# Rebuilding the opening of a fused deformable-convolution and expert kernel

### What does this kernel compute?

```python
def reference(x, L0_conv_w_off, L0_conv_w_deform, L1_conv_Wr, L1_conv_We, L1_conv_Ws):
    # layer 0: an offset conv 3x3 gives 18 offsets a pixel; 9 taps x 4 corners are
    # gathered, weighted bilinearly and multiplied with w_deform
    offsets = _offset_conv(_gn(x), w_off)
    x = x + _deform_conv(_gn(x), offsets, w_deform)
    # layer 1: top-1 of 4 experts for each pixel, and a shared product
    probs = softmax(t @ Wr); gate = one_hot(argmax(probs))     # t: tokens of _gn(x)
    x = x + einsum(gate, t @ We) + t @ Ws
    return x
```

### What does the change do?

- The rims are written from one unit of the empty ring. That unit is zeroed first, and staging no longer waits for the rims.
- In the opening six buffers inside the ring take the table's chunks, one for each chunk of a strip, in place of two. Each has its own semaphore. Two chunks are turned beside each of the first three patches, in place of one beside each of five patches and one behind them.
- TensorE runs 24 transposes of the identity behind the group sums of image 0. ScalarE runs one Sqrt at its start.
- The residual strips 0 to 3 of image 0 are loaded on ScalarE's queue in step -2, in place of one at each strip of step 0.
- Image 1's strips 3 and 4 are loaded behind the last table writes of image 0. Their statistics, image 1's norm chain and the staging of its first strip go into the first strip of image 0's step; the offset rounds and chunks of image 1's first strip come later there (`FIRST_*_AT`).
- GpSimd's picks of the first patch go ahead of its wait for the table, and in image 0 each strip waits for its own offsets only.

```diff
+ZERO_UNIT = 5
+WARM_TURNS = 24
+EARLY_RESID = STRIPS - 1
+FIRST_PART_AT = [14, 18, 22, 26, 30]
+FIRST_ADD_AT = [16, 20, 24, 28, 33]
+FIRST_CHUNK_AT = [15, 19, 23, 27, 31, 32]
+LATE_STATS, LATE_BEFORE, LATE_SUMS, LATE_MIDDLE, LATE_AFTER, LATE_STAGE = 8, 8, 9, 9, 10, 11
+FIRST_CHUNKS = 2
...
+        def turned_buffer(q, c):
+            if q >= STRIPS:
+                return turned[:, c % 2, :, :]
+            half = CHUNK * CH
+            return corners[0:TROW, c // 2, half * (c % 2):half * (c % 2 + 1)].rearrange("p (i c) -> p i c", i=CHUNK)
...
-                zeros = strip[0:WIDE, 0, :, :].rearrange("p r c -> p (r c)")
+                zeros = corners[0:WIDE, ZERO_UNIT, :]
...
-                if step.only_table:
+                if step.only_table and not last:
                     if s > 0:
                         sp.wait_ge(staged, STAGE * (s + 1))
-                        for i in range(s - 1, STRIPS if last else s):
-                            load_x(step.refill, i)
+                        load_x(step.refill, s - 1)
...
+                if step.only_table and last:
+                    sp.wait_ge(staged, STAGE * STRIPS)
+                    for i in range(s - 1, STRIPS):
+                        load_x(step.refill, i)
...
+                    if s == 0 and j == 0:
+                        pool.wait_ge(rim_out, 16 * 4 * IMAGES)
+                        if step.sample == 0:
+                            for c in range(CHUNKS):
+                                pool.wait_ge(first_table_out[c], 16 * 2 * STRIPS)
...
+            nc.scalar.activation(turned[:, 0, 0, 0:1], zero[0:TROW, :], ACT.Sqrt)
...
+            def early_residual():
+                for r in range(EARLY_RESID):
+                    act.dma_start(x1[:, r, :, :, :].rearrange("p h r c -> p h (r c)"),
+                                  x[0, :, :, STRIP_PIX * r:STRIP_PIX * (r + 1)].rearrange("h p n -> p h n")
+                                  ).then_inc(resid_in, 16)
...
+                        if step.sample == 0 and first and l == LATE_AFTER:
+                            gn_take_root(chain_of[i - 1, "x"])
+                        if step.sample == 0 and first and LATE_STAGE <= l < LATE_STAGE + STAGE // 2:
+                            if l == LATE_STAGE:
+                                act.wait_ge(gn_dve, GN_OPS * (chain_of[i - 1, "x"] + 1))
+                                act.wait_ge(offs_done, STRIPS)
+                            stage(0, 2 * (l - LATE_STAGE), True)
+                            stage(0, 2 * (l - LATE_STAGE) + 1, True)
...
+                            if step.only_refill:
+                                for _ in range(WARM_TURNS):
+                                    nc.tensor.transpose(p_turn[:, 0:P], idn[:, :], idn[:, :])
...
+            def late_stats(i, step, l):
+                first_late, n = HALVES * STAT_PIECES // STRIPS * (STRIPS - 2), HALVES * STAT_PIECES // STRIPS * 2
+                if l < LATE_STATS:
+                    for m in range(n * l // LATE_STATS, n * (l + 1) // LATE_STATS):
+                        x_stat(step.table, first_late + m)
+                if l == LATE_BEFORE:
+                    dve.wait_ge(x_stats, HALVES * STAT_PIECES * (step.table + 1))
+                    gn_before(chain_of[i - 1, "x"], stat_x)
+                if l == LATE_MIDDLE:
+                    gn_middle(chain_of[i - 1, "x"], x_sums)
+                if l == LATE_AFTER:
+                    gn_after(chain_of[i - 1, "x"], scale_x, shift_x, True)
```

More of the change, by code:

```diff
@@ L114, in each_strip, with schedule @@
     body(STRIPS - 1, False, True)
+def schedule(step, first):
+    if step.sample == 0 and first:
+        return FIRST_PART_AT, FIRST_ADD_AT, FIRST_CHUNK_AT
+    return PART_AT, ADD_AT, CHUNK_AT
 def beside(slots, l):
@@ L242, in build @@
         table_copied = sem("table_copied")
+        first_table_out = [sem(f"first_table_out{i}") for i in range(CHUNKS)]
         table_out = [sem(f"table_out{i}") for i in range(2)]
@@ L268, in build @@
         ROUTE = 4
-        ZEROED = 7
+        ZEROED = 8
         CONSTS = 8
@@ L275, in build @@
             "scalar": [(val_ready, 1), (part_copied, 1), (table_copied, 1)],
+            "gpsimd": [(unit_free, RING)],
             "tensor": [(conv_done, 1), (mask_done, 1), (moe_done, 1)],
@@ L357, in strip_body @@
                         sp.wait_ge(out_stored, 16 * START + (q - STRIPS) * 16)
-                    sp.dma_start(x1[:, bass.ds(q % STRIP_RING, 1), :, :, :].rearrange("p o h r c -> p (o h) (r c)"),
-                                 x[step.sample, :, :, bass.ds(STRIP_PIX * s, STRIP_PIX)].rearrange("h p n -> p h n")
-                                 ).then_inc(resid_in, 16)
-                if step.only_table:
+                    if q >= EARLY_RESID:
+                        sp.dma_start(x1[:, bass.ds(q % STRIP_RING, 1), :, :, :].rearrange("p o h r c -> p (o h) (r c)"),
+                                     x[step.sample, :, :, bass.ds(STRIP_PIX * s, STRIP_PIX)].rearrange("h p n -> p h n")
+                                     ).then_inc(resid_in, 16)
+                if step.only_table and not last:
                     if s > 0:
                         sp.wait_ge(staged, STAGE * (s + 1))
-                        for i in range(s - 1, STRIPS if last else s):
-                            load_x(step.refill, i)
+                        load_x(step.refill, s - 1)
                 elif last and step.sample is not None and step.refill is not None:
@@ L379, in strip_body @@
                         f = (PATCH * s + RIM) * WIDE + TROW * CHUNK * c
-                        src = turned[:, c % 2, :, :]
+                        src = turned_buffer(STRIPS * step.table + s, c)
+                        written = first_table_out[c] if step.only_table else table_out[c % 2]
                         sp.dma_start(t[bass.ds(f, TROW * CHUNK), 0:CH].rearrange("(i p) c -> p i c", p=TROW),
-                                     src).then_inc(table_out[c % 2], 16)
+                                     src).then_inc(written, 16)
                         sp.dma_start(t[bass.ds(f - WIDE, TROW * CHUNK), CH:2 * CH].rearrange("(i p) c -> p i c", p=TROW),
-                                     src).then_inc(table_out[c % 2], 16)
+                                     src).then_inc(written, 16)
+                if step.only_table and last:
+                    sp.wait_ge(staged, STAGE * STRIPS)
+                    for i in range(s - 1, STRIPS):
+                        load_x(step.refill, i)
                 if step.expert is not None:
@@ L404, in _ @@
         def _(pool):
+            start(pool, "gpsimd")
+            nc.gpsimd.memset(corners[:, ZERO_UNIT, 0:2 * CH], 0.0).then_inc(zeroed, 1)
             nc.gpsimd.memset(strip[:, :, :, :], 0.0).then_inc(zeroed, 1)
@@ L411, in _ @@
             nc.gpsimd.memset(strip_odd, 0.0).then_inc(zeroed, 1)
-            nc.gpsimd.memset(corners[:, 0, 0:1], 0.0).then_inc(unit_free, RING)
-            pool.wait_ge(unit_free, RING)
             def strip_body(step, s, last):
                 q = STRIPS * step.sample + s
+                if step.sample == 0:
+                    pool.wait_ge(prepped, START + PREP * (s + 1))
                 for j in range(COLS):
@@ L435, in strip_body @@
                     pool.wait_ge(picked, PICKED * (g + 1))
+                    if s == 0 and j == 0:
+                        pool.wait_ge(rim_out, 16 * 4 * IMAGES)
+                        if step.sample == 0:
+                            for c in range(CHUNKS):
+                                pool.wait_ge(first_table_out[c], 16 * 2 * STRIPS)
+                        else:
+                            for half in range(2):
+                                pool.wait_ge(table_out[half], 16 * START + 16 * CHUNKS * STRIPS * step.sample)
                     for v in range(UNITS // COLS):
@@ L448, in _ @@
                 if step.sample is not None:
[L450 to L453, removed]
+                    if step.sample > 0:
+                        pool.wait_ge(prepped, START + PREP * STRIPS * (step.sample + 1))
                     each_strip(step, lambda s, first, last: strip_body(step, s, last))
@@ L527, in copy_chunk @@
                 act.wait_ge(table_turned, CHUNKS * q + c + 1)
-                act.wait_ge(table_out[c % 2], 16 * START + 16 * 2 * (CHUNKS // 2 * q + c // 2))
-                nc.scalar.activation(turned[:, c % 2, :, :], bank[0:TROW, :, :], ACT.Copy).then_inc(table_copied, 1)
+                if q >= STRIPS:
+                    act.wait_ge(table_out[c % 2], 16 * START + 16 * 2 * (CHUNKS // 2 * (q - STRIPS) + c // 2))
+                elif q > 0:
+                    act.wait_ge(first_table_out[c], 16 * 2 * q)
+                nc.scalar.activation(turned_buffer(q, c), bank[0:TROW, :, :], ACT.Copy).then_inc(table_copied, 1)
             def first_table_body(i, step, s, last):
@@ L536, in first_table_body @@
                     copy_part(g, part_banks[g % 2], part_bufs[g % 2])
```

(62 more changed lines are left out.)

### What does the profiler show before the change?

The page is one execution under the profiler, slowest core; times in us unless marked ns, Lnnn a source line. Parts: engine busy times, 40 slices in busy tenths (PEclk is TensorE's granted clock), DMA queues, the critical chain, the costliest instruction groups (busy, mean ns, idle before and its releaser), DMA issues. The chain is left out here.

```text
span 3364.2 us, 57589 instructions
## 1 busy us (share of the span) xinstructions
PE 3175.2 (94%) x19496; PEld 2641.9 (79%) x19496; DVE 2732.1 (81%) x6951; ACT 1682.8 (50%) x3249; POOL 1804.4 (54%) x2312
## 2 busy tenths in 40 slices
PE   5698898988999999999999999999999999999999
PEld 3476676766788888887788888888878888888888
DVE  3588888879788888888888888888889989999643
ACT  3455555555554555554455454555545555555211
POOL 0266666656455555554555555555556666666100
PEclk9899999999999999999999999999999999999999
DMA  7899999999899999999899999999999999999301
GB/s 257 268 388 379 389 373 375 397 391 360 283 328 347 327 345 337 340 343 355 317 312 347 324 360 314 357 321 346 324 331 351 361 359 345 365 352 361 119 32 47
DMA packets 338739, 1087.36 MB, mean 323 GB/s; under 512 B 36816, under 2 KB 91632, under 8 KB 338192
## 3 DMA queue, kind: packets, MB, share of 16 engines
q0 software_dynamic: 259200, 943.83, 76.7%
q1 hardware_dynamic: 79248, 139.86, 11.6%
HBM read 1000.23 MB, written 83.33 MB: 322 GB/s over the span
## 5 line engine op out<-in xcount | busy, mean ns | idle before, releaser
L442 POOL DMA_INDIRECT corners<-table,entry x1800 | 1692.9, 940 | 1165.2 <-PE p_turn L633 716.9
L885 DVE SCALAR_TENSOR_TENSOR p_blend<-corners,weight,p_blend 128x256 f32<-128x256 f32 x3600 | 1493.6, 483 | 385.8 <-ACT p_blend L472 379.4
L649 PE MATMUL p_acc<-val,wdef 128*128 128x256 f32 x7200 | 1726.4, 383 | 0.0
L649 PEld LDWEIGHTS p_acc<-val,wdef 128*128 128x128 f32 x7200 | 1315.2, 193 | 143.0
L481 ACT ACTIVATE val<-p_turn 128x512 f32<-128x512 f32 x900 | 535.7, 595 | 1208.9 <-PE p_turn L633 1161.6
L472 ACT ACTIVATE p_blend<-corners,small,weight 128x256 f32<-128x256 f32 x1800 | 958.4, 563 | 196.4 <-DMA corners<-table,entry 159.6
L885 DVE SCALAR_TENSOR_TENSOR corners<-corners,weight,p_blend 128x256 f32<-128x256 f32 x1800 | 780.0, 475 | 0.0
L633 PE MATMUL p_turn<-idn,corners 128*128 128x128 f32 x3600 | 577.1, 281 | 133.1 <-DVE corners L885 118.7
L633 PEld LDWEIGHTS p_turn<-idn,corners 128*128 128x128 f32 x3600 | 427.7, 144 | 279.4 <-issue 195.1
L769 PE MATMUL p_moe<-xm,wexp 128*128 128x256 f32 x1800 | 469.3, 384 | 0.0
L769 PEld LDWEIGHTS p_moe<-xm,wexp 128*128 128x128 f32 x1800 | 335.2, 191 | 53.8 <-issue 12.8
(11 more groups left out here) (102 smaller groups left out, 1439.2 us busy)
## 6 DMA issues: line engine op xcount, KB each, us to landing
table<-turned SPq DMA_DIRECT2D x240, 224.0 KB
corners<-table,entry POOLq DMA_INDIRECT x1800, 6.2
xin<-x_in_dram SPq DMA_DIRECT2D x20, 1280.0 KB, 10.7
x<-x_in_dram SPq DMA_DIRECT2D x20, 1280.0 KB, 10.4
out_dram<-x SPq DMA_DIRECT2D x20, 1280.0 KB, 9.4
wdef<-w_deform_dram SPq DMA_DIRECT2D x1, 2304.0 KB, 9.6
table<-strip SPq DMA_DIRECT2D x8, 168.0 KB
wexp<-w_expert_dram SPq DMA_DIRECT2D x1, 1024.0 KB, 10.5
```

Source lines behind the costliest of these rows:

```text
L442: nc.gpsimd.indirect_dma_start(corners[:, local % RING, :], None, tables[step.sample][:, :], bass.IndirectOffsetOnAxis(ap=entry[j][:, t, k ...
L649: mm = nc.tensor.matmul(p_acc[g % 2][:, PIX * m:PIX * (m + 1)], wdef[:, HALVES * k + h, P * m:P * (m + 1)], val[:, l % 2, h, :], start=(k ...
L885: nc.vector.scalar_tensor_tensor(out=corners[:, unit, 0:CH] if c == 3 else acc, in0=corners[:, unit, CH * c:CH * (c + 1)], scalar=weight[j ...
```

### What were the times without the change?

| | |
|---|---|
| time, median of 3 runs | 3363.62 us (3359.82 to 3365.86) |
| profiled execution: time, span | 3365.99 us, 3364.2 us |
| busy: TensorE, VectorE, ScalarE, GpSimd | 94%, 81%, 50%, 54% |
| gathers, `corners<-table,entry` | 1800, 943.83 MB |
| image loads `xin` and residual loads `x` | 20 of 1280 KB each |

### Did it help?

Faster: a run takes 0.51% less time than it did.

The changed kernel takes 3345.43 us, median of 6 runs (3339.99 to 3348.21); beside it the kernel before takes 3364.66 us (3357.07 to 3369.83). The ratio is 0.9949, 95% interval 0.9934 to 0.9964. The spans of the two profiled executions are 3364.2 and 3343.1 us.

What follows compares the result with a forecast made beforehand. TensorE was taken to pace the opening until 136 us, then full DMA engines with VectorE at 87.62%. Terms -14 - 3.5 + 4 = -13.5 gave about 3350; forecast 3349 us, range 3340 to 3358.

Steps and rivals of the forecast that it cites:

- The first gather: End of image 0's opening: last table write lands near 122 us, first gather about 14 us before 136.33, start's 2.4 included.
- The start: Opening's start: early Sqrt, rims from the ring and warm-up turns give 4.0 us, four residual issues cost 1.6; net 2.4.
- Residual strips off the full DMA: Image 0's step: four residual strips leave the full DMA, two late strips enter; 7 us less, half counted, 3.5.
- Image 1's late strips: Image 0's first strip: 16 statistics, 7.6 us, and a chain with two round trips load VectorE; charged 4 us.
- The slower way out: Image 0's first strip: late strips share gathers' DMA, VectorE stalls blends, chain holds engines; over 20 us lost; slower given 0.05.

### Why was the prediction right in direction and size, and where its steps failed?

Forecast were 3349 us, 3340 to 3358, some 14.6 us faster. Measured were 3345.43 us, faster by 19.2 us by the medians, or 0.51% (0.36 to 0.66%) by the ratio. Direction and range held. The sum of its terms was 13.5 us; one term's reason failed, one was mis-sized, and one was missing. The lead below is how much earlier than in the kernel before GpSimd starts the copy of a patch's entries (25 patches an image).

**Main cause.** Image 0's table is complete earlier, because its chunks no longer wait for one of two buffers to be written out. With residual and late strips where they stood before, so that of the change the table's part of the opening is left (and a moved wait of TensorE, told below), the kernel took 3344.29 us, ratio 0.9934 (0.9918 to 0.9951), no slower than the whole change. With only the six buffers taken back to two, the changed kernel took 3363.75 us, ratio 0.9992, and its first gather was at 141.11 us in place of 123.72. The kernel before with only the residual strips early had it at 141.33, so without the six buffers the rest of the change brought the gather 0.2 us. Six buffers with the chunks in their old order were not tried. The waits of the kernel before, from 40 to 125 us, name the cause:

```profile
ACT turned L530 <- DMA table<-turned: 25.3, 15, 7.6
```

ScalarE's copies wait 25.3 us for their own writes. The waits in the last strip are the ones that the first gather sees. Before, two of its copies wait 7.63 and 3.16 us, and the last table write is issued at 130.43; in the changed kernel (last line) it is issued at 118.45:

```profile
123.11 0.60 ACT L530 ACTIVATE turned<-p_strip 112x512 f32<-112x512 f32 x1 [7.63 <-DMA table<-turned]
...
128.33 0.60 ACT L530 ACTIVATE turned<-p_strip 112x512 f32<-112x512 f32 x1 [3.16 <-DMA table<-turned]
...
130.43 0.49 SPq L383 DMA_DIRECT2D table<-turned  x1
...
118.45 0.78 SPq L407 DMA_DIRECT2D table<-corners  x1
```

TensorE's offset rounds are not faster: the last one starts at 120.05, before it was at 119.19. The time from that start to the first gather fell from 17.1 to 3.7 us. The other two moves, residual strips early and image 1's strips late, bring nothing measurable as a pair: 0.9949 with both, 0.9934 without.

**The first gather, put at 122 us: nearly right.** It came at 123.72, 12.6 us earlier, and the first product 11.6 us earlier. The 1.7 us that it lacks are about what the start fell short by, 1.9 us. Three reasons were given for it: copies that find a free buffer, the sixth chunk turned earlier, and no load of image 1 in front of it. The first is shown above; the second was not tried alone; the third brought at most 0.7 us, as told below. The forecast also had the picks done by then. With GpSimd's waits for all offsets and the table put back ahead of its picks, the gather came 4.5 us later and the product 3.3 us.

**The start, put at 2.4 us: wrong.** The first offset round began 0.5 us earlier and took 4.48 us as before. The step that failed was that warm-up turns would make it a 2.42 us round, and that four residual issues on ScalarE cost 1.6 us. They took 2.44 us, TensorE idled 3.49 us behind its turns, and its granted clock was 0.50 (1.2 GHz) when the round ran. Without the issues the idle time was 1.53 us, the clock stayed at 1.00 (2.4 GHz) and the round took 2.42 us. So in this execution the issues cost 1.67 us of staging (30.84 against 29.17) and 2.06 us of a slow round, 3.7 us; with the residual strips put back alone the first gather came 3.8 us earlier, at 119.95. The size of the second part changes with the length of the turns: in two other kernels with the same start they took 5.36 us in place of 4.21, TensorE idled 2.37 and 2.43 us, and the round took 3.44 and 3.52 us. With image 1's strips loaded in the opening again, the first gather was at 124.46 with the four issues and at 119.70 without them: 4.8 us. The Trainium skill, "TensorE: Matmul & The Clock Gate", section "What's actually happening", says that the slow level is the default and activity lifts it; the trace agrees, with 0.50 after the longer idle stretch and 1.00 after the shorter.

**Residual strips off the full DMA: right mechanism, mis-sized.** The raw price was four times 3.5 us, and half of the net with the late strips was counted, 3.5 us. In image 0's step the lead grew from 6.5 us at patch 5 to 15.8 at patch 25; with the residual strips loaded at their strips again it was 6.6 and 6.0, and that kernel took 3355.88 us, ratio 0.9975. So the move is worth about 10 us in that step, of the 14 us that the four loads were priced at. The opening pays for it: with this move alone in the kernel before, the lead grew by 8.6 us in the step, but the first gather was 5.0 us later and the time 3360.76 us, ratio 0.9997. The Trainium skill, "DMA: Bandwidth & Descriptors", section "Issuing engines are not separate DMA queues", says that DMAs started by any engine run on the same 16 engines; that agrees with a gain that comes from when the loads run, while the queue that they moved to cost ScalarE 2.44 us.

**Image 1's late strips, put at 4 us on VectorE: about right in size, and the move was no gain.** 4.7 us of lead were lost in the first strip (6.5 at patch 5, against 11.2 with image 1's strips loaded and normed in the opening again), while VectorE was busy 38.38 of 40 us from 140 to 180 (32.88 with them in the opening). All four kernels with the late strips lose 4.8 to 5.5 us between the first product and patch 5, the other three at most 0.4. The statistics were not moved without the loads and the slots that go with them, so that VectorE is the reason is argued from its busy time. The forecast also let the absence of these loads help the table; with them back in the opening the first gather was at 124.46, 0.7 us later. That kernel took 3337.28 us, ratio 0.9917 (0.9894 to 0.9941), the lowest here; the profile's spans put it 6.1 us below the changed kernel (3343.1 - 3337.0), and its four times, 3335.94 to 3338.95 us, lie below all six of that kernel.

**One step was missing.** The lead jumps from 15.8 to 20.0 us between patches 25 and 28, where image 1's step begins. The diff also moves a wait of TensorE:

```diff
-                    pe.wait_ge(staged, STAGE * (q + 1))
...
+                            if l == min(part_at + chunk_at):
+                                pe.wait_ge(staged, STAGE * (q + 1))
```

Before, TensorE waited at the start of a strip for the staging of the next image's strip; the waits of 820 to 880 us show what it cost at the turn to image 1's step:

```profile
PE p_turn L633 <- ACT strip L490: 3.1, 1, 3.1
```

From 160 to 3300 us the kernel before has two such waits, 5.3 us in all; the changed kernel has none. All five other kernels with the moved wait gain 3.1 to 4.0 us there, and the one without it, the kernel before with only the residual strips early, gains none (3.0 at patches 25 and 28). GpSimd's early picks, which the change makes in every image, are not the reason: the kernel with its waits put back ahead of the picks gains 3.7 us there too. This was read from the traces; the wait alone was not tried.

Terms at patch 28, each from the difference of two leads: 11.6 at the first product, -5.1 in the first strip, +9.3 to patch 25, +4.2 to patch 28, 20.0 us. The forecast's terms were 14, -4, +3.5 and nothing. Two of them came out 3.5 us lower together and two 10.0 us higher, so that the sum came as near as it did is in part luck.

**The slower way out, 3371 us, did not come.** The late strips did load beside the first gathers, but VectorE did not wait for them: its late statistics follow blends directly. The sharing of the DMA shows where the residual strips are loaded at their strips: with first gathers at 119.95 and 119.70, the first product came at 140.14 with the late strips and at 134.77 with image 1's strips loaded in the opening. In the changed kernel it cost little: from the first gather to the first product took 16.2 us, before it was 15.2.

### What carries over to other kernels?

Where an engine copies into a few buffers that a DMA drains, look in the waits for the copy's wait on its own write, and at who waits for the copying engine; idle memory of a later stage (a ring not yet in use) can take that wait away. A move of several parts at once can hide a part that costs: here the late strips and their statistics cost 4.7 us of lead in the first strip while the whole change was faster. Look at the gap between warm-up work and the work that it is to warm: here DMA issues in another engine's chain widened it, and the round ran slow.

### What did the runs show of the hardware?

- The same round of 36 offset matmuls took 4.48 us after 3.49 us of idle TensorE and 2.42 us after 1.53 us, both behind the same 24 turns. The other kernels with these turns lie in line: 2.42 us after 0.69 us of idle, 3.44 after 2.37, 3.52 after 2.43, 4.48 after 3.30. In the kernel before the clock column reads 1.00 while its first round takes 4.48 us, so there the length of the round tells the level and not the column.
- Four loads of 1280 KB issued on ScalarE's queue held that engine 2.44 us, 0.61 us each.
- An earlier gather brought nothing while other loads filled the DMA: with the residual strips loaded at their strips again, and image 1's late strips still beside the first gathers, the first gather went out 3.8 us earlier than in the changed kernel (119.95 against 123.72), and the first product started no earlier (140.14 against 139.94). With image 1's strips loaded in the opening as well, a first gather at 119.70 did bring the product forward, to 134.77. From 120 to 140 us the DMA of the former was full (share 1.02, 409 GB/s):

```profile
120.00:140.00 20.00, 1.82 (x8) 1.44 (x9) 8.80 (x26) 3.92 (x7) 11.41 (x12) 0.55 1.02 409
```
